# Attention guard matmuls: separate bf16 copies of turned q and k instead of strided high halves of the f32 tiles

**Profile.** The page is one execution under the profiler, slowest core; times in us unless marked ns, Lnnn a source line. Parts: engine busy times, 40 slices in busy tenths (PEclk is TensorE's granted clock), DMA queues, the critical chain, the costliest instruction groups (busy, mean ns, idle before and its releaser), DMA issues.

```text
span 694.2 us, 13273 instructions
## 1 busy us (share of the span) xinstructions
PE 619.9 (89%) x4567; PEld 488.3 (70%) x4567; DVE 531.7 (77%) x1285; ACT 401.8 (58%) x1339; POOL 262.4 (38%) x338
## 2 busy tenths in 40 slices
PE   4447989989889999999899999999999999999936
PEld 3236767767678777777687777777787788777725
DVE  7997788979676757877878668787763776769697
ACT  4256756766777646566667366667563666654531
POOL 2115664334332643334235533333332454331232
PEclk9998999999999999999999999999999999999977
DMA  9237342352593113233332222322243322010001
GB/s 271 71 146 242 116 159 69 108 159 78 162 328 103 67 41 100 101 101 104 99 113 96 97 100 99 100 100 99 100 160 99 99 101 99 16 32 1 1 0 61
DMA packets 36972, 72.86 MB, mean 105 GB/s; under 512 B 3342, under 2 KB 28586, under 8 KB 32810
## 3 DMA queue, kind: packets, MB, share of 16 engines
q1 hardware_dynamic: 36720, 72.00, 31.1%
q10 hardware_dynamic: 186, 0.02, 0.0%
HBM read 59.41 MB, written 12.60 MB: 104 GB/s over the span
## 4 chain that ended last, share of the span: by engine, by line
PE 63%; DVE 25%; issue 6%; ACT 3%; POOL 2%; DMA 1%; SPq 0%; DVEq 0%; ACTq 0%
PE bank L709 13%; PE bank L589 11%; PE bank L689 11%; PE bank L596 6%; PE bank L661 5%; PE bank L733 3%; DVE Cb L1737 3%; PE bank L690 3%; DVE nm L1722 3%; PE bank L675 2%; PE bank L723 2%; PE bank L819 1%; PE bank L828 1%; PE bank L748 1%; PE bank L873 1%
## 5 line engine op out<-in xcount | busy, mean ns | idle before, releaser
L709 PEld LDWEIGHTS bank<-V,Pt 128*128 128x128 f32 x1024 | 126.5, 191 | 38.2 <-DVE Cb L1737 25.4
L1324 POOL TENSOR_TENSOR diag<-identb,nm 128x512 bf16<-128x512 bf16 x64 | 67.1, 1049 | 213.9 <-DVE nm L1722 213.8
L1064 ACT ACTIVATE square<-bank 128x128 bf16<-128x128 f32 x372 | 98.4, 276 | 83.3 <-PE bank L589 55.3
L709 PE MATMUL bank<-V,Pt 128*128 128x129 f32 x1024 | 137.6, 277 | 9.0 <-DVE Cb L1737 8.8
L689 PE MATMUL bank<-QT,KTt 128*128 128x512 f32 x256 | 132.7, 600 | 2.4 <-POOL diag L1324 2.4
L1047 ACT ACTIVATE Pt<-bank 128x512 f32<-128x512 f32 x128 | 76.8, 600 | 76.6 <-PE bank L690 73.2
L1722 DVE TENSOR_REDUCE nm<-bank 128x2 f32<-128x512 f32 x128 | 82.0, 682 | 31.9 <-PE bank L675 31.8
L1309 POOL TENSOR_TENSOR rs<-ve,mhalf 128x6 f32<-128x6 f32 x64 | 94.9, 1482 | 5.3
L1735 DVE RECIPROCAL ro<-bank 128x2 f32<-128x2 f32 x128 | 21.3, 166 | 85.5 <-PE bank L709 85.0
L589 PE MATMUL bank<-WQ,xq 128*128 128x256 f32 x512 | 79.1, 297 | 4.8 <-DVE nm L1722 2.5
L1737 DVE SCALAR_TENSOR_TENSOR Cb<-bank,ro,ism 128x128 bf16<-128x128 f32 x256 | 78.1, 347 | 4.5
(11 more groups left out here) (233 smaller groups left out, 1033.8 us busy)
## 6 DMA issues: line engine op xcount, KB each, us to landing
WQ<-wq_split SPq DMA_DIRECT2D x24, 1024.0 KB, 7.7
WH<-wh_split SPq DMA_DIRECT2D x24, 384.0 KB, 8.9
wq_split<-WQ SPq DMA_DIRECT2D x8, 1024.0 KB, 4.5
ism<-smooth_inverse SPq DMA_DIRECT2D x32, 256.0 KB, 6.3
wst<-in_L_xattn_wproj SPq DMA_DIRECT2D x16, 256.0 KB, 4.0
wh_split<-WH SPq DMA_DIRECT2D x8, 384.0 KB, 3.5
wst<-in_L_xattn_wq SPq DMA_DIRECT2D x8, 256.0 KB, 5.1
wst<-in_L_xattn_wqx SPq DMA_DIRECT2D x8, 256.0 KB, 5.0
```

Source lines behind the costliest of these rows:

```text
L709: last = nc.tensor.matmul(o[:, h * (P + 2):h * (P + 2) + P + 1], Pt[:, x, k, h * S + t * P:h * S + (t + 1) * P], V[u % 2][:, x, k, 0:P + 1 ...
L1064: last = A(square[:, t, h], head(t, h), ACT.Square, accum_out=ss[:, t, h:h + 1])
L1324: gp.tensor_tensor(diag[u % 2][:, x], identb[:].unsqueeze(1).to_broadcast([P, HPG * NT, P]), nm[u % 2][:, x].rearrange("p h t -> p (h t)") ...
```

**Starting point.**

- median of 3 runs: 697.09 us
- profiled execution: 695.98 us
- its span: 694.2 us
- TensorE matmul busy: 619.9 us (89%), 4567 instructions
- TensorE weight load busy: 488.3 us (70%)
- VectorE busy: 531.7 us (77%), 1285 instructions
- ScalarE busy: 401.8 us (58%), 1339 instructions
- GpSimd busy: 262.4 us (38%), 338 instructions
- chain that ended last: PE 63%, DVE 25%, issue 6%, ACT 3%, POOL 2%
- granted clock of TensorE: 0.983 of full speed

**Computes.**

```python
def _gqa(q, k, v):
    scale = 1.0 / np.sqrt(q.shape[-1])
    scores = jnp.einsum('bsghd,btgd->bghst', q, k) * scale
    p = jax.nn.softmax(scores, axis=-1)
    return jnp.einsum('bghst,btgd->bsghd', p, v)

q = _ln(_fp8_linear_pertensor(ln_out, wq, wq_scale, q_in_scale).reshape(b, s, g, hpg, d), qln_w, qln_b)
k = _ln(_fp8_linear_pertensor(ln_out, wk, wk_scale, k_in_scale).reshape(b, s, g, d), kln_w, kln_b)
core = _gqa(q, k, v).reshape(b, s, nh * d)          # the self part, x == 0 in the kernel
xout = _gqa(qx, kx, vx).reshape(b, s, nh * d)       # the cross part, x == 1
```

**Modification.** It adds two bf16 tiles, QTh and KTh, one of each and not two in turn as QT and KTt. After each evacuation the f32 values are copied into them: q and k of the self part by VectorE (`halves`), k of the cross part by GpSimd (`half`), q of the cross part by ScalarE right behind its evacuation. `guard` reads the copies and waits for them; each copy waits until the guards of the unit before are done. A copy rounds to bf16 where the view cut off the low bits; the maxima only shift the exponent. `scores` still reads the f32 tiles.

```diff
@@ -150,6 +150,8 @@
         Qn = eb("Qn", [P, NT, 6, P])
         QT = [eb(f"QT{i}", [P, 2, HPG * S]) for i in range(2)]
         KTt = [eb(f"KTt{i}", [P, 2, S]) for i in range(2)]
+        QTh = eb("QTh", [P, 2, HPG * S], BF16)
+        KTh = eb("KTh", [P, 2, S], BF16)
         V = [eb(f"V{i}", [P, 2, NT, P + 4]) for i in range(2)]
         nm = [eb(f"nm{i}", [P, 2, HPG, NT]) for i in range(2)]
         diag = [eb(f"diag{i}", [P, 2, HPG * NT, P], BF16) for i in range(2)]
@@ -269,10 +271,6 @@
         fin = h3
         V0, G0, R0, K0 = D // 2, D // 2 + D, D // 2 + 2 * D, D // 2 + 2 * D + H3
 
-        def high(turned, x):
-
-            return turned[:, x, :].bitcast(BF16).rearrange("p (n e) -> p n e", e=2)[:, :, 1]
-
         def rows3(buffer, l):
             return buffer[:, l * NT:(l + 1) * NT]
 
@@ -298,7 +296,7 @@
 
             "xq_ready xqT_done xqT_evac ffn_done ffn_read zT_done lnT_evac y4_ready xq4_ready "
 
-            "qkv_done q1_done v_ready ss_ready rs_ready norm_done tr_done qt_evac smax_done "
+            "qkv_done q1_done v_ready ss_ready rs_ready norm_done tr_done qt_evac hi_ready kxh_ready qxh_ready smax_done "
             "max_ready diag_ready st_done exp_done pv_done o_evac cq_ready cT2_done catT_evac proj_done x3_ready "
 
             "ve3_ready pw3_ready h3_ready h3T_done h3T_evac conv_ready silu_ready proj3_done qkv3_evac rotated dl_ready "
@@ -663,7 +661,11 @@
 
             def guard(u, x):
 
-                pe.wait_ge(s["qt_evac"], 4 * u + (4 if x else 2))
+                if x == 0:
+                    pe.wait_ge(s["hi_ready"], 2 * (u + 1))
+                else:
+                    pe.wait_ge(s["kxh_ready"], u + 1)
+                    pe.wait_ge(s["qxh_ready"], u + 1)
                 for t in range(NT):
                     o = GUARD_BANK[t]
                     if x:
@@ -671,9 +673,8 @@
                     elif t:
                         pe.wait_ge(s["qt_evac"], 4 * u + 3)
                     for h in range(HPG):
-                        q0 = h * S + t * P
-                        last = nc.tensor.matmul(o[:, h * S:(h + 1) * S], high(QT[u % 2], x)[:, q0:q0 + P],
-                                                high(KTt[u % 2], x), start=True, stop=True)
+                        last = nc.tensor.matmul(o[:, h * S:(h + 1) * S], QTh[:, x, h * S + t * P:h * S + (t + 1) * P],
+                                                KTh[:, x, :], start=True, stop=True)
                     last.then_inc(s["smax_done"], 1)
 
             def scores(u, x, t):
@@ -1087,6 +1088,11 @@
                     act.wait_ge(s["tr_done"], 3 * u + n)
                     A(o, i, ACT.Identity, scale=vc(f"L1_xattn_{name}ln_w"), bias=vc(f"L1_xattn_{name}ln_b")
                       ).then_inc(s["qt_evac"], 1)
+                    if name == "qx":
+                        act.wait_ge(s["qt_evac"], 4 * (u + 1))
+                        if u:
+                            act.wait_ge(s["smax_done"], 4 * u)
+                        A(QTh[:, 1, :], o, ACT.Copy).then_inc(s["qxh_ready"], 1)
 
             def outputs(u):
                 g = u % G
@@ -1308,6 +1314,13 @@
                 chain.wait()
                 gp.tensor_tensor(rs[:, t, :], ve[:, t, :], mhalf[:, 0:6], ALU.pow).then_inc(s["rs_ready"], 1)
 
+            def half(u):
+
+                pool.wait_ge(s["qt_evac"], 4 * u + 3)
+                if u:
+                    pool.wait_ge(s["smax_done"], 4 * u)
+                gp.tensor_copy(KTh[:, 1, :], KTt[u % 2][:, 1, :]).then_inc(s["kxh_ready"], 1)
+
             def narrow_parts(g):
 
                 pool.wait_ge(s["wl_ready"], 3 * (g + 1))
@@ -1345,6 +1358,7 @@
             powers(0, 1)
             norm(1, 0)
             narrow_parts(2)
+            half(0)
 
             inv_freq = (1.0 / np.float32(10000.0) ** (np.arange(0, DK3, 2, dtype=np.float32) / np.float32(DK3))).astype(np.float32)
             for l in range(B):
@@ -1410,6 +1424,8 @@
                     norm(nb, 2)
                 if 0 < u - UNITS + 7 < B:
                     rotate_weights3(u - UNITS + 7)
+                if u + 1 < UNITS:
+                    half(u + 1)
                 if u == 2:
                     narrow_parts(5)
                 if u == UNITS - 3:
@@ -1714,6 +1730,16 @@
                 v.tensor_tensor(Qn[:, t, 4:6, :], QB[2 * t + 1][:].rearrange("p (x j c) -> p x j c", x=2, j=2)[:, :, 0, :],
                                 rs[:, t, 4:6].unsqueeze(2).to_broadcast([P, 2, P]), ALU.mult).then_inc(s["norm_done"], 1)
 
+            def halves(u):
+
+                q, k = QT[u % 2], KTt[u % 2]
+                if u:
+                    dve.wait_ge(s["smax_done"], 4 * u)
+                dve.wait_ge(s["qt_evac"], 4 * u + 1)
+                v.tensor_copy(QTh[:, 0, :], q[:, 0, :]).then_inc(s["hi_ready"], 1)
+                dve.wait_ge(s["qt_evac"], 4 * u + 2)
+                v.tensor_copy(KTh[:, 0, :], k[:, 0, :]).then_inc(s["hi_ready"], 1)
+
             def maxima(u, x, t):
 
                 dve.wait_ge(s["smax_done"], 4 * u + 2 * x + t + 1)
@@ -1794,6 +1820,7 @@
             normalise(0, 0)
             normalise(0, 1)
             middle(1, 0)
+            halves(0)
             maxima(0, 0, 0)
             maxima(0, 0, 1)
             low_weights(3, 0, HEAD_BANK[3][0])
@@ -1970,6 +1997,7 @@
                     middle(nb, step)
                 for r in round_of(u, 0):
                     low_weights(*r)
+                halves(u + 1)
                 outputs(u, 1, 0)
                 maxima(u + 1, 0, 0)
                 maxima(u + 1, 0, 1)
```

**After the run.** The kernel now needs 0.57% more time.

The changed kernel took 701.05 us, the median of 4 runs (700.14 to 701.66), against 696.97 us of the kernel before in 4 runs (695.98 to 697.51). The ratio is 1.0057, with a 95% interval of 1.0044 to 1.0072: slower by 4.1 us. The profiled execution took 699.97 us with a span of 698.1 us, 3.9 us over the span before.

What follows compares the result with a forecast made beforehand. The prediction took TensorE, 89% busy, to set the pace where the change acts. Later guards summed to 3.2 + 3.0 + 4.8 = 11 us, of which 7 us remain after absorption: 704 us, from 697.5 to 713 us.

Steps and rivals of the forecast that it cites:

- The strided read costs TensorE nothing: Guard matmuls on TensorE: four take 0.62 us strided against 0.61 us contiguous, so the change gains no time there.
- The ScalarE and GpSimd copies are free: Copies for the second guard, about 4 us later: both engines are idle there, so they should cost nothing.
- The length of the copies: VectorE copies of q and k before the first guard: 0.43 and 0.25 us, 0.7 us in a unit.
- A quiet unit costs 0.2 us, 16 of them 3.2 us: Where VectorE is idle, mainly k's copy is added and the guard starts about 0.2 us later; some 16 units, 3.2 us.
- Three units with the feed-forward work cost 1.0 us each: Units like that at 307 us: copies queue behind VectorE's other work, guard 1.0 us late; 3 units, 3.0 us.
- 12 units with short other work ahead of the copies cost 0.4 us each, 4.8 us: Units where VectorE has a short layer norm or weight preparation: 0.4 us each, 12 units, 4.8 us.
- A sum of 11 us, of which 4 us are taken up in later gaps: Over 31 units: 11 us of guard delay, part absorbed in later gaps where TensorE waits for VectorE; 7 us remain.
- The strongest way to not slower: Copies all in VectorE's idle time, small delays absorbed, contiguous weight loads save a little: 696 us; faster 0.08, same 0.14.

**Why the prediction was right, and where a term was off.**

I predicted a slower kernel, 704 us (697.5 to 713); it took 701.05 us against 696.97 us. The guards are the bf16 products of q and k for the maxima of the softmax; there are two in each of 32 units (a unit is one batch row and one group), the first for the self part. The main cause of the 4.1 us: VectorE copies q and k between their evacuation and the first guard matmul, and where these copies come late the guard waits for them and TensorE stands idle. The numbers that show it: with the VectorE copies alone the kernel took 701.28 us, with the copies of the cross part alone 697.27 us. How much a copy costs goes by the unit: with the cross part's copies and the VectorE copies in two units alone, 13 and 21, where other VectorE work stands in front, the kernel took 698.75 us; with them in the 21 units of 9 to 31 other than these two it took 697.74 us. Each number is the median of its runs. In the traces of the kernels before and after, the work of the last unit comes 4.24 us later: 1.76 us of it arise in units 13 and 21, 1.92 us by unit 8, 0.56 us in the others.

- **The strided read costs TensorE nothing: right.** I read it off two groups of four matmuls of the same shape, 0.62 and 0.61 us. A kernel that made and awaited all copies but read the strided halves took 701.36 us, no more than the changed kernel within the spread of the runs, and the median guard matmul went from 275 to 273 ns with the change. The page "SBUF — State Buffer" of the Trainium skill, section "Door 1: The DMA port swizzle", says that a bf16 read can stride up to 8 elements at full speed; the trace agrees for a stride of 2, with these numbers.
- **The ScalarE and GpSimd copies are free: right, as far as it is measured.** With them alone the ratio to the kernel before was 1.0 (0.999 to 1.0011). They feed the second guard, which in unit 13 starts at 314.64 us, 3.6 us after ScalarE's copy ends at 311.07 us. One small effect is there: in units 13 and 21 the GpSimd copy runs when VectorE's cast of q begins, and that cast takes 0.51 us and not 0.43 us.
- **The length of the copies: nearly right.** I took 0.43 and 0.25 us from a neighbouring 0.43 us operation; the medians are 0.427 and 0.293 us.
- **A quiet unit costs 0.2 us, 16 of them 3.2 us: the term that was mis-sized.** k's copy does come on top of its evacuation, but the guard had slack in front of it. Before, it stood behind a group of matmuls with the values, and started 0.88 us after k's evacuation did, which is when the copies are done too (0.88 us in unit 15). The guard starts 0.06 us later. In units 9, 10, 18 and 26 the slack was missing (0.62 to 0.67 us before, 0.95 us after), yet most of that is taken up as well. 21 such units took the kernel from 697.27 to 697.74 us, 0.02 us for each. By the traces it is 0.04 us: from unit 8 to 31 the delay against the kernel before grew by 0.63 us with these copies and shrank by 0.24 us without them.
- **Three units with the feed-forward work cost 1.0 us each: right in mechanism, 1.8 us instead of 3.0.** In units 13 and 21 the guard came 1.1 us late (2.01 against 0.88 us after k's evacuation starts) and everything after it 0.88 us late. The same copies put ahead of one 0.69 us addition cut each jump to 0.3 us and the kernel to 699.89 us. The third, unit 5, was not hit: TensorE turns weights there ahead of q and k, so q arrives after the feed-forward work is over (the addition ends at 154.67 us, q's evacuation begins at 155.17 us), and the guard came only 0.17 us late (1.02 against 0.85 us).
- **12 units with short other work ahead of the copies cost 0.4 us each, 4.8 us: too many, and the largest delay had another cause.** Outside units 13 and 21 and the 21 quiet ones, 1.9 us arise by unit 8. Weight preparation on VectorE stands in front of the copies in units 1, 4 and 5 (guards 0.30, 0.34 and 0.17 us later; in unit 4 it started 1.26 us and not 0.92 us after k's evacuation did), and of those counted as quiet unit 17 has a little of such work (1.09 against 0.89 us). In unit 2 the guard came 0.64 us later although VectorE had been idle for 1.22 us: its cast of q waited for a GpSimd operation, a wait that the prediction did not have (see the last section). In unit 7 VectorE had been idle for 3.01 us; there the slack in front of the guard was missing (0.61 us before, 0.93 us after). These causes are read from the traces; no kernel had the copies in units 0 to 8 alone.
- **What units 0 to 8 cost in all is not known closely.** By difference, 4.0 us for the VectorE copies in all units (701.28 less 697.27) less 1.5 us for units 13 and 21 and 0.5 us for the quiet ones leave 2.0 us. This takes the parts to add up, and the medians mix executions in which the clock fell with others. The profiled executions of the same four kernels, in all of which it fell, took 702.12, 697.26, 698.78 and 697.82 us and leave 2.8 us, so the share of units 0 to 8 is known to about 1 us.
- **A sum of 11 us, of which 4 us are taken up in later gaps: both too high, and the nearness in part luck.** The guards came 6.4 us later in sum over units 1 to 31, not 11 us, and 2.2 us of that were taken up, not 4 us. No row stood behind the 4 us. Two terms that were too large partly cancel in 704 us; the range, 15.5 us wide, would have held a wide choice of them.

The strongest way to not slower supposed that the copies fall in VectorE's idle time throughout. In the 21 quiet units it nearly holds; it fails in units 13 and 21 and in five of the units 1 to 8, which was enough.

**What to carry to other kernels.**

A strided read that runs at full rate leaves nothing to gain: compare the operation's row with one of the same shape on contiguous data first. Here a new step on an in-order engine cost by what that engine had in front of it when the data arrived, more than by its length: count the units in which it is busy then, price the quiet ones by the slack ahead of the consumer, and look for GpSimd work beside a new VectorE copy. If such a copy is needed, put it ahead of the unrelated work where the data comes early; here one operation's place was worth 1.2 us of 4.1.

**What I had not expected of the hardware.**

**A VectorE cast waits for a GpSimd operation.** In unit 2 the copy of q took 1.04 us instead of 0.43. Timeline of the kernel after:

```profile
99.05 1.27 POOL L1306 TENSOR_TENSOR tmp<-tmp 128x512 f32<-128x512 f32 x1
...
99.56 1.04 DVE L1739 CAST QTh<-QT 128x512 bf16<-128x512 f32 x1 [1.22 <-ACT QT L1089]
...
101.06 0.61 PE L676 MATMUL bank<-KTh,QTh 128*128 128x256 bf16 x4 [0.47 <-DVE KTh L1741]
```

GpSimd ends at 100.32 us and the cast at 100.60, 0.28 us later. Over this unit the delay against the kernel before grows from 0.26 to 0.85 us, so this wait is the largest part of the 1.9 us by unit 8. In the kernel with the self part's copies alone the GpSimd operation had ended at 100.79 us before the cast of q began at 101.63 us, and the cast took 0.43 us. In unit 13 GpSimd's own copy of the change ends at 310.20 us and the VectorE cast at 310.48, 0.28 us later again, 0.51 us long; with the GpSimd copies taken out that cast took 0.43 us. The page "SBUF — State Buffer" of the Trainium skill, section "SBUF: two separate sides", says that VectorE in a two-port mode and GpSimd hold a shared pair of ports exclusively for a whole instruction. The trace agrees in so far as the cast's end follows the end of the GpSimd operation; no run here shows whether the cast runs in that mode.

**The clock fell in some executions and not in others.** Between 96 and 102 us TensorE restarts after 2.6 us idle. Stretches of the kernel after, then of the one with the cross part's copies alone (busy time and count of PE, PEld, DVE, ACT, POOL, then granted clock, DMA share, GB/s):

```profile
96.00:99.00 3.00, 2.66 (x24) 2.66 (x25) 1.99 (x7) 0.80 (x2) 3.00 (x3) 1.00 0.00 0
99.00:102.00 3.00, 2.42 (x23) 1.93 (x21) 2.40 (x6) 2.97 (x7) 1.75 (x3) 1.00 0.88 228
```

```profile
96.00:99.00 3.00, 2.96 (x18) 2.96 (x19) 1.69 (x5) 0.52 (x1) 3.00 (x4) 0.69 0.00 0
99.00:102.00 3.00, 3.00 (x24) 2.97 (x23) 0.20 (x2) 2.63 (x6) 1.42 (x2) 0.74 0.71 228
```

In the second TensorE was granted 1.2 GHz for part of the time: 12 transposes took 2.60 us where the kernel before took 1.47 us at 2.4 GHz, and units from 2 on came 1.7 us later. All eight profiles have the idle time of 2.6 us just before; those of the kernels before, after and with the unread copies lack the episode, the other five have it. So delays are compared above within each profile, from unit to unit, and the whole by the medians. The medians suffer from it too. The times of the kernel with the self part's copies alone are 700.48, 700.48, 702.08 and 702.12 us, and its profiled execution, with the episode, took 702.12 us; with the unread copies they are 700.62, 700.85, 701.87 and 702.10 us, and the profiled one, without the episode, took 700.85 us. That the episode divides the executions without a profile too is likely but not shown. Differences of a few tenths of a microsecond between two medians say little here.
